# Rounded three-part down products in eleven of the 24 expert steps of an eight-core Flamingo block

**Trace summary.** The page is one execution under the profiler, slowest core; times in us unless marked ns, Lnnn a source line. Parts: engine busy times, 40 slices in busy tenths (PEclk is TensorE's granted clock), DMA queues, the critical chain, the costliest instruction groups (busy, mean ns, idle before and its releaser), DMA issues.

```text
span 194.1 us, 3317 instructions; the slowest of 8 cores (193.4 to 194.1 us)
## 1 busy us (share of the span) xinstructions
PE 180.0 (93%) x1179; PEld 155.6 (80%) x1179; DVE 146.0 (75%) x260; ACT 120.1 (62%) x234; POOL 95.4 (49%) x90
## 2 busy tenths in 40 slices
PE   5688998878999999999999999999999999988893
PEld 4564765546789999999999999999999999865682
DVE  0569999996793849989479895888958988266682
ACT  3699899899515656887658876746867225133221
POOL 2129787996304854555845858548583204011400
PEclk9999999999999999999999999999999999999999
DMA  6999990000036986655997556552222100000000
GB/s 167 251 305 328 347 334 17 0 0 0 3 87 194 246 289 164 160 169 165 228 289 190 165 167 161 157 165 59 53 57 58 40 3 2 0 0 3 0 0 27
DMA packets 8671, 24.51 MB, mean 126 GB/s; under 512 B 1352, under 2 KB 1480, under 8 KB 8272
## 3 DMA queue, kind: packets, MB, share of 16 engines
q1 hardware_dynamic: 8368, 23.21, 40.2%
q10 hardware_dynamic: 288, 1.10, 2.5%
HBM read 24.18 MB, written 0.13 MB: 125 GB/s over the span
## 4 chain that ended last, share of the span: by engine, by line
PE 66%; DVE 13%; POOL 8%; issue 5%; ACT 4%; DMA 2%; POOLq 1%; DVEq 0%; ACTq 0%
PE banks L776 22%; PE banks L788 21%; PE banks L774 11%; POOL dBu L306 5%; PE banks L757 4%; DVE hs L972 2%; DMA pa<-in_pa 2%; DVE prod L982 2%; ACT L412 1%; POOL taps L329 1%; DVE work L923 1%; PE banks L678 1%; PE banks L670 1%; POOL rstd L297 1%; DVE stats L908 1%
## 5 line engine op out<-in xcount | busy, mean ns | idle before, releaser
L323 POOL TENSOR_TENSOR wlo<-rawgu,whi 128x512 fp32r<-128x512 f32 x44 | 55.7, 1288 | 38.7 <-ACT whi L434 38.7
L776 PE MATMUL banks<-xsp,whi 128*128 128x256 f32 x352 | 64.1, 283 | 0.0
L776 PEld LDWEIGHTS banks<-xsp,whi 128*128 128x128 f32 x352 | 54.6, 190 | 0.1
L774 PE MATMUL banks<-xsp,wlo 128*128 128x256 f32 x176 | 51.9, 295 | 0.0
L788 PE MATMUL banks<-rawd,work 128*128 128x256 f32 x192 | 44.9, 379 | 0.0
L972 DVE TENSOR_TENSOR_SCAN hs<-banks,dBu 128x512 f32<-128x512 f32 x32 | 38.9, 1217 | 1.5
L540 ACT ACTIVATE work<-banks 128x512 f32<-128x512 f32 x24 | 14.3, 598 | 39.8 <-PE banks L776 34.3
L788 PEld LDWEIGHTS banks<-rawd,work 128*128 128x128 f32 x192 | 34.9, 190 | 3.9
L774 PEld LDWEIGHTS banks<-xsp,wlo 128*128 128x128 f32 x176 | 33.5, 190 | 1.0
L1070 DVE SCALAR_TENSOR_TENSOR work<-work,banks 128x512 f32<-128x512 f32 x24 | 16.5, 688 | 19.5 <-ACT work L540 19.4
L445 ACT ACTIVATE banks<-delta,Aneg 128x255 f32<-128x255 f32 x64 | 27.7, 466 | 2.6 <-DVE hs L972 2.5
(11 more groups left out here) (190 smaller groups left out, 207.4 us busy)
## 6 DMA issues: line engine op xcount, KB each, us to landing
rawgu<-in_experts SPq DMA_DIRECT2D x24, 512.0 KB, 5.4
rawd<-in_experts SPq DMA_DIRECT2D x24, 256.0 KB, 2.9
stage<-in_wffn SPq DMA_DIRECT2D x2, 1024.0 KB, 14.4
stage<-in_wffn ACTq DMA_DIRECT2D x1, 1024.0 KB, 8.0
taps<-in_taps SPq DMA_DIRECT2D x1, 640.0 KB, 6.4
pb<-in_pb SPq DMA_DIRECT2D x1, 489.5 KB, 6.4
pb<-in_pb SPq DMA_DIRECT2D x1, 360.0 KB, 3.9
pa<-in_pa SPq DMA_DIRECT2D x1, 257.5 KB, 3.3
```

Of the source, the lines that this page charges most:

```text
L323: pool.tensor_tensor(wlo[:, s % NSP, z], rawgu[:, s % NGU, z], whi[:, s % NSP, z].bitcast(F32), ALU.subtract).then_inc(sm("lo_done"), 1)
L774: pe.matmul(to, l4[:, k, g, f], xsp[:, k, 0], start=(k == 0), stop=False)
L776: ins = pe.matmul(to, h4[:, k, g, f], xsp[:, k, i], start=False, stop=(i == 1 and k == KD - 1))
```

**Starting point.**

| | before |
|---|---|
| time, median of 3 | 196.13 us |
| profiled execution: its own time | 195.91 us |
| its span (slowest core) | 194.1 us |
| spans of the cores | 193.4 to 194.1 us |
| TensorE busy | 180.0 us (93%) |
| VectorE busy | 146.0 us (75%) |
| ScalarE busy | 120.1 us (62%) |
| GpSimd busy | 95.4 us (49%) |
| granted TensorE clock, cores | 0.998 to 1.0 |

**Reference program.**

```python
def body(acc, ws):
    wgu, wd, we = ws
    gu = x @ wgu
    gate, up = jnp.split(gu, 2, axis=-1)
    act = jax.nn.silu(gate) * up
    out = act @ wd                       # the down product
    return (acc + we[:, None] * out, None)
final, _ = lax.scan(body, zeros, (gate_up_weights, down_weights, combine.T))
```

**Patch.** In the steps of `FINE` the down product is three matmuls for each one, on rounded weights and activations (`dhi`, `ahi`) and their rests (`dlo`, `alo`), with three buffers of each. ScalarE rounds, GpSimd subtracts. GpSimd's loop runs five iterations longer, since the rest of a step's activations is taken five iterations on; the additions of pairs 5 to 7 still stand behind the loop. `bThi` and `bTlo` of the last layer now share memory with `whi` and `wlo`.

```diff
@@ -58,6 +58,8 @@
 EARLY_HI = {6: (2, (0,)), 8: (2, (1,)), 10: (3, (0,)), 12: (3, (1,))}
 EARLY_REST = {9: (2, (0,)), 12: (2, (1,))}
 SUMS = {4: 1, 14: 2}
+FINE = (3, 4, 6, 9, 11, 14, 15, 16, 18, 21, 22)
+NF = 3
 SUMED = {4: 0, 9: 1, 15: 2}
 STATE = {5 + k + k // 4: k for k in range(DS)}
 YACC = {s + NSP: k // 2 - 1 for s, k in STATE.items() if k % 2 and k > 1 and s + NSP < STEPS}
@@ -178,6 +180,10 @@
         whi = sb("whi", [P, NSP, GUW], F32R)
         wlo = sb("wlo", [P, NSP, GUW], F32R)
         xsp = sb("xsp", [P, KD, 2, L], F32R)
+        dhi = sb("dhi", [P, NF, DWW], F32R)
+        dlo = sb("dlo", [P, NF, DWW], F32R)
+        ahi = sb("ahi", [P, NF, TW], F32R)
+        alo = sb("alo", [P, NF, TW], F32R)
         act = work[:, 0:NACT]
 
         taps1 = sb("taps1", [P, DC + 1, DI])
@@ -197,7 +203,7 @@
         fq = fth
 
         hadr = sb("hadr", [P, KD, D], F32R)[:]
-        bThi, bTlo = [sb(f"bT{i}", [P, HID], F32R)[:] for i in range(2)]
+        bThi, bTlo = whi[:, 0], wlo[:, 0]
         x2, x3 = us[0][:, 0], us[0][:, 1]
         qs = delta[0][:, 1]
         xT3 = du[0][:].rearrange("p h t -> p (h t)")[:, 0:KD * P].rearrange("p (k t) -> p k t", k=KD)
@@ -353,8 +359,29 @@
             pool.tensor_tensor(xsp[:, :, 1], xT, xsp[:, :, 0].bitcast(F32), ALU.subtract).then_inc(sm("xlo_ready"), 1)
             pool.wait_ge(sm("y1_ready"), 1)
             pool.wait_ge(sm("comb_ready"), 1)
-            for s in range(EARLY, STEPS):
-                rest_of(s)
+            def down_rest(s):
+
+                i = FINE.index(s)
+                pool.wait_ge(sm("dhi_done"), i + 1)
+                if i >= NF:
+                    pool.wait_ge(sm("down_ready"), FINE[i - NF] + 1)
+                pool.tensor_tensor(dlo[:, i % NF], rawd[:, s % NDW], dhi[:, i % NF].bitcast(F32), ALU.subtract).then_inc(sm("dlo_done"), 1)
+
+            def act_rest(s):
+
+                i = FINE.index(s)
+                pool.wait_ge(sm("ahi_done"), i + 1)
+                if i >= NF:
+                    pool.wait_ge(sm("down_ready"), FINE[i - NF] + 1)
+                pool.tensor_tensor(alo[:, i % NF], act[:, s % NACT], ahi[:, i % NF].bitcast(F32), ALU.subtract).then_inc(sm("alo_done"), 1)
+
+            for s in range(EARLY, STEPS + 5):
+                if s - 5 in FINE:
+                    act_rest(s - 5)
+                if s < STEPS:
+                    rest_of(s)
+                if s - 4 in FINE:
+                    down_rest(s - 4)
                 if s in YACC:
                     yacc(YACC[s])
             for m in range(len(YACC), NPAIR):
@@ -549,14 +576,34 @@
             pick_experts(1)
             act_e.wait_ge(sm("lsub_ready"), 1)
             A(probs[:], left[:], ACT.Exp).then_inc(sm("pexp_ready"), 1)
+            def act_round(s):
+
+                i = FINE.index(s)
+                act_e.wait_ge(sm("wmul_done"), s + 1)
+                if i >= NF:
+                    act_e.wait_ge(sm("down_ready"), FINE[i - NF] + 1)
+                A(ahi[:, i % NF], act[:, s % NACT], ACT.Copy).then_inc(sm("ahi_done"), 1)
+
+            def down_round(s):
+
+                i = FINE.index(s)
+                act_e.wait_ge(sm(f"ld_dw{s % NDW}"), 16 * (s // NDW + 1))
+                if i >= NF:
+                    act_e.wait_ge(sm("down_ready"), FINE[i - NF] + 1)
+                A(dhi[:, i % NF], rawd[:, s % NDW], ACT.Copy).then_inc(sm("dhi_done"), 1)
+
             for s in range(STEPS):
                 c, j = divmod(s, CSTEPS)
                 tanh_gate(s)
+                if s - 1 in FINE:
+                    act_round(s - 1)
                 if s == 1:
                     act_e.wait_ge(sm("combT_turned"), 1)
                     A(combT[:], PS[:, COMB, 0:L], ACT.Copy).then_inc(sm("combT_ready"), 1)
                 if EARLY <= s + NSP < STEPS:
                     round_up(s + NSP)
+                if s in FINE:
+                    down_round(s)
                 if STATE.get(s + 1):
                     exp_dA(1, STATE[s + 1])
                 if j == 2 and c + 2 < NCH:
@@ -779,15 +826,24 @@
 
             def down(s):
 
-                pe.wait_ge(sm(f"ld_dw{s % NDW}"), 16 * (s // NDW + 1))
-                pe.wait_ge(sm("wmul_done"), s + 1)
-                w3 = rawd[:, s % NDW].rearrange("p (b d) -> p b d", b=SB)
+                if s in FINE:
+                    i = FINE.index(s)
+                    pe.wait_ge(sm("dlo_done"), i + 1)
+                    pe.wait_ge(sm("alo_done"), i + 1)
+                    dh, dl = [w[:, i % NF].rearrange("p (b d) -> p b d", b=SB) for w in (dhi, dlo)]
+                    parts = ((ahi[:, i % NF], dh), (ahi[:, i % NF], dl), (alo[:, i % NF], dh))
+                else:
+
+                    pe.wait_ge(sm(f"ld_dw{s % NDW}"), 16 * (s // NDW + 1))
+                    pe.wait_ge(sm("wmul_done"), s + 1)
+                    parts = ((act[:, s % NACT], rawd[:, s % NDW].rearrange("p (b d) -> p b d", b=SB)),)
                 for b in range(SB):
                     for j in range(NT):
                         t = slice(b * L + j * P, b * L + (j + 1) * P)
-                        ins = pe.matmul(PS[:, DOWN, j * D:(j + 1) * D], act[:, s % NACT, t], w3[:, b],
-                                        start=(s == 0 and b == 0 and j == 0),
-                                        stop=(s == STEPS - 1 and b == SB - 1), skip_group_check=True)
+                        for a, w3 in parts:
+                            ins = pe.matmul(PS[:, DOWN, j * D:(j + 1) * D], a[:, t], w3[:, b],
+                                            start=(s == 0 and b == 0 and j == 0),
+                                            stop=(s == STEPS - 1 and b == SB - 1), skip_group_check=True)
                 ins.then_inc(sm("down_ready"), 1)
 
             def spread_comb(c):
```

**Predicted.** TensorE was taken to bound the expert stage. From 196.1 us, 2.6 us gained by faster down products, 0.4 us of stalls and 1.9 us lost in the tail gave 195.8 us, range 194.7 to 197.2 us.

**Outcome.** Slower: a run takes 1.8% more time than it did.

The changed kernel takes 199.64 us, the median of 4 runs (199.53 to 199.86), against 196.12 us before (median of 4): a ratio of 1.0181 with a 95% interval of 1.0163 to 1.0199. It is 3.5 us slower, where 0.3 us faster was forecast. Two of the five executions of the last experiment, 219.26 and 218.72 us, had cores at a mean granted clock of 0.82 to 0.90, and are left out of its figures.

What follows compares the result with a forecast made beforehand.

Steps and rivals of the forecast that it cites:

- The gain of a rounded down product: TensorE, expert stage: 1.73 us a product falls to 1.44 us; nine products end the last gate and up product 2.6 us earlier.
- GpSimd's added subtractions fit into a step: GpSimd, steps of the expert stage: about 57 operations in 17 steps, 4.3 us a step against some 4.6 us.
- ScalarE's lateness costs 0.4 us: ScalarE, after the step with the second sum of absolute values: lateness delays a scan, then a spread of B, 0.4 us.
- The tail loses 1.9 us by the late addition: Tail: pair 5's addition behind the loop delays the last C product; last down product starts at 7.1 instead of 5.2 us.
- The strongest way to the other side: Most changed steps: VectorE and ScalarE fall behind TensorE, early gain halved, tail's loss stays, 197.1 us; chance of slower 0.24.

Runs made afterwards that it cites:

- the last experiment: The kernel before, full fp32 down products kept, with only GpSimd's addition of pair 5 held back until after the last tanh and repeated subtractions: ratio 1.0175 to the kernel before.

**Why the prediction was wrong.**

The main cause of the 3.5 us lost is where GpSimd adds pair 5 of the states into y1. The change made GpSimd's loop five iterations longer and left this addition behind it, so it came after the rest of step 22's activations; VectorE's last product with C waited 4.4 us for it, and the last down product started 7.37 us instead of 5.2 us after the last gate and up product. On five of eight cores TensorE's clock fell to half around that hole. These two cost 3.7 us, and the faster down products, which were to win 2.6 us, won only 0.3 us ahead of the tail. With that one addition moved into the loop, and all else of the change kept, the kernel took 195.34 us instead of 199.64 us. With only that addition held back in the kernel before, it took 1.0175 times the time of before, as much as the whole change (1.0181).

Point by point:

- **The gain of a rounded down product, 0.29 us each, 2.6 us for nine: right.** The starts of the down products draw together by 0.28 us behind each changed one, 2.5 us for nine. With most of the waits taken away, the down product of step 20 started 2.20 us earlier than before. The Trainium skill, in "FP8 and Floating Point Precision", section "TensorE Precision Notes", has a true fp32 product take four passes through the array. The trace agrees with that price: a full fp32 product of 256 columns took 0.43 us (eight records at 0.216 us for four products) against 0.12 us for a rounded one, so three rounded ones win only a sixth.
- **GpSimd's added subtractions fit into a step, 4.3 us of work against 4.6 us: right.** It was busy up to 9.7 us of ten, and between 70 and 160 us no wait of TensorE, VectorE or ScalarE names it as the engine waited for.
- **ScalarE's lateness costs 0.4 us: this step failed, and the term was mis-sized.** It cost about 2.2 us: nine products at 0.28 us give 2.5 us, and 0.3 us of that was left at the down product of step 20. TensorE had one wait of 0.92 us and one of 0.70 us. The forecast went by ScalarE's share of busy time, and expected the second sum of absolute values, in step 14, to hurt through a late scan and then a late spread of B. It didn't ask what each new rounding waits for. The late spread of B came at the first steps instead: VectorE multiplies step 3's activations late, so their rounding stopped ScalarE for 2.35 us; and in step 14 it was the sum itself that TensorE waited for. With these two roundings put behind the sums, and pair 5 in the loop, the kernel took 193.54 us, 1.8 us less than with pair 5 in the loop alone.
- **The tail loses 1.9 us by the late addition: the chain was right, and one term was left out.** The last down product was forecast to start 7.1 us after the last gate and up product and started at 7.37 us, 0.3 us later. The step that failed here is the end of the sum, which took the last product at its old length. TensorE had stood idle for 2.62 us ahead of it; on five of eight cores in the profiled execution the granted clock fell from 1.00 to 0.50, that is from 2.4 to 1.2 GHz, and the product took 3.44 us on the slowest core instead of 1.89 us. The time is that of the slowest core, so one core's fall is enough. With 24 matmuls of nothing in the hole every core kept its clock and the kernel took 198.17 us, 1.5 us less. The Trainium skill, in "TensorE: Matmul & The Clock Gate", section "HAM oscillation — how this bites in real kernels", tells of a kernel whose TensorE waits for a transfer, is throttled, and starts its next work cold. The trace shows the same behind a single wait, here for VectorE: the slowest core did the product behind it at 0.50.

The sum as measured: -2.5 us for nine products, +2.2 us of stalls in the middle, +2.2 us of later start in the tail, +1.5 us of clock, which makes +3.4 us; measured were +3.5 us. The strongest way to the other side had been put at 197.1 us and had two of the parts (the early gain halved, the tail's loss), but left more of the early gain than the 0.3 us that was measured, and had no clock in it. As the forecast saw the late addition and still came out at 0.3 us faster, the error lies mainly in these two terms, 1.8 us of stalls and 1.5 us of clock, and not in the reading of the chain.

What stays open: about 0.6 us of the 2.2 us of stalls is in no wait that the profile names. Some 0.5 us of it went when the two roundings were moved, so that part belongs to ScalarE's order there, but by which wait wasn't tried. Why the clock fell on some cores and held on others behind the same hole isn't shown. Nor was it tried how much rounding all 24 down products would bring.

**What to carry to other kernels.**

When a loop on one engine is lengthened to serve a new product, look at what stands behind the loop: small work that other engines wait for moves back with it, and here one addition of 1.27 us decided between 199.6 and 195.3 us. Place each new instruction on an engine that works in order by what it waits for, not only by how long it takes. Where a forecast leaves a hole on TensorE near the end of a stage, price the work behind the hole at both clock levels, and by the core that fares worst.

**What the runs showed of the hardware.**

- The same hole of 2.62 us on TensorE halved the clock of some cores and not of others, in the same execution: the clock fell on five cores, and the product behind it took 3.44 us on core 5 and 1.97 us on core 0. The holes of 0.92 and 0.70 us in the middle of the stage left the clock at 1.00. Behind a hole of 2.13 us, in the kernel with pair 5 held back alone, it took 3.65 us on the slowest core.
- Matmuls whose results nobody reads held the clock over this hole: 24 of them, 2.79 us long, kept all eight cores at 0.997 or more in four runs.
- Up to 9.9 us of ten busy on ScalarE and 9.7 us on GpSimd left the durations of VectorE's instructions as they were: its multiplication of 128x512 took 0.687 us before and after, its scan 1.22 us. Both read one operand from `banks`.
